# Second attention: the exponentials run two steps ahead, between the extras of a step's halves

## The chip, the cores and the metric

The kernel runs on one core of a Trainium2 chip. The metric is device time in microseconds (us) for one launch. The engines are named as in the profile: PE is TensorE (PEld its weight loads), ACT is ScalarE, DVE is VectorE, POOL is GpSimd, and SP is SyncE, which here only issues DMAs.

## The reference

The reference computes two layers on x (8 batches of 256 tokens, 128 channels) with a context of 1601 rows per batch:

```python
x = x + _L0_xattn_ref(_layernorm(x), ctx_1024, ...)   # 16 heads
x = x + _L0_ffn_ref(_layernorm(x), ...)               # 8 experts, tokens chosen by top-k over all scores
x = x + _L1_xattn_ref(_layernorm(x), ctx_1024, ...)   # the "second attention"
x = x + _L1_ffn_ref(_layernorm(x), ...)               # 6 low-rank routed experts
```

The change lies in the third line only:

```python
def _L1_xattn_ref(x, y, Wq, bq, Wk, bk, Wv, bv, Wr, br):
    Q = x @ Wq + bq;  K = y @ Wk + bk;  V = y @ Wv + bv
    K_hat = cos(K @ Wr + br)
    probs = softmax(Q @ K_hat.T)
    return probs @ V
```

Here y is the context of the batch. The kernel folds Wk and Wr into one matrix. It applies Wv after the product of the probabilities with the context.

## The kernel before

The program is a sequence of four blocks: attention_0, moe_0, attention_1 and ffn_1. The second attention, `attention_1`, takes one batch per stage, so there are 8 stages, c = 0 to 7. Stages 1 to 4 are in a loop that runs twice with two stages in its body; the others are written out. A stage handles 13 chunks of 128 context rows (the last has 65) in 7 steps, two chunks per step. The names in the profile begin with `b_`.

Each engine has its own instruction queue in program order, and semaphores tie the queues together. In step j, PE does the following in each of the two halves k = 0 and 1:

- `pv(j, k)` (L1951): the product of the exponentials of step j with the context chunk.
- `qk(j + 2, k)` (L1853 to L1855 and L1936): the scores two steps ahead. Queries and keys are each split into a high and a low part, so a score takes three products, and a fourth (L1936) subtracts the row maximum. In steps 5 and 6 these are the scores of steps 0 and 1 of the next stage.
- the "extras" of slot 2j + k: single pieces of work that prepare the next two stages or finish the last one.

The extras stand in a hand-written table of 14 slots per stage, which every engine reads with its own part of each item:

```python
COS, K_HI, MAX, SHIFT = [1, 1, 1, 1], [3, 4, 5, 6], [4, 5, 6, 7, 8, 8, 9, 9], 9
TRANSPOSE, ANGLE = [6, 7, 9, 10], [9, 10, 11, 12]
```

The items that the prediction speaks of are these:

- `den` (slot 1, in stages 1 to 7): PE sums the denominators of the previous stage (L1904, L1906), and DVE takes the reciprocal (L2151).
- `cos` (four pieces, all in slot 1): ACT makes the cosine of the angles of the next stage's keys (L2001, a Sin).
- `k_hi` (slots 3 to 6): ACT rounds a piece of the cosines to the high part of the keys (L2013). POOL then makes the low part (L1819).
- `max` (slots 4 to 9): PE makes the products of the high parts of queries and keys (L1899), and DVE reduces them to row maxima (L2136). A product `max` i with i < 4 waits on PE for the piece i of `k_hi`: `pe.wait_ge(k_hi_done, at(it, 8, 4 * s + i + 1))`.
- `proj` (slot 5): PE applies Wv to the previous stage's output (L1910, L1914).
- `cT` and `angle` (slots 6, 7, 9, 10 and 9 to 12): transposed context and the angles for the stage after the next. PE writes them to one of two banks (`b_work`), ACT and DVE empty these (L1994, L2115, L2125), and PE waits for a bank that is still in use.

The exponentials of step j are `exp(it, c, j)` on ACT (L2029). There are four buffers for the scores and four for the exponentials. An `exp` waits for its scores, for the buffer to be free of `pv`, and for POOL's sums of the denominators. For j = 2 in stages 1 to 7 it waits in place of the last for PE's `den` product of this stage (`filled(act, it, ...)`), since that product still reads the buffer. Exp and Sin need different ACT tables, so there is one ACT_TABLE_LOAD (line 2001) ahead of the `cos` pieces and one (line 2029) behind them. Copies (`k_hi`, `cT`) run with either.

Of the kernel before, what the change touches and what calls it, by code (L numbers as in the profile page):

```python
# [31 lines left out]
def at(it, per, first):  # L32

    return first if it is None else it * per + first
# [47 lines left out]
def layer_norm_on_scalar(nc, act, stats, var_ready, std_ready):  # L82

    for g in range(TILES // LN_GROUP):
        var = stats[:, g * LN_GROUP:(g + 1) * LN_GROUP, 1]
        act.wait_ge(var_ready, g + 1)
        nc.scalar.activation(var, var, ACT.Sqrt).then_inc(std_ready, 1)
# [1526 lines left out]
def attention_1(nc, ctx_in, ffn_loads, CT, FT, XS, ident):  # L1614
# [7 lines left out]
    STEPS = (NC + 1) // 2  # L1622
# [6 lines left out]
    def prep_of(c, kind):  # L1629

        return c + 2 if kind in ("cT", "angle") else c + 1
# [57 lines left out]
    with ExitStack() as es:  # L1689
# [51 lines left out]
        def filled(eng, it, use):  # L1741
            eng.wait_ge(bank_full[use % 2], at(it, TURN // 2, use // 2 + 1))
# [4 lines left out]
        def stages(eng, body):  # L1747

            body(None, 0)
            with eng.Fori(0, 2) as it:  # L1750
                for c in (1, 2):
                    body(it, c)
            for c in range(5, STAGES):
                body(None, c)

        def flags(it, c):

            return c > 0, it is not None or c + 1 < STAGES, it is not None or c + 2 < STAGES

        def the_plan(it, c):  # L1760
            return plan(c, *flags(it, c))

        def step_of(it, c, first):
            return at(it, 2 * STEPS, c * STEPS + first)

        def before_in_buffer(it, c, j):

            if j >= 4:
                return step_of(it, c, j - 3)
            return step_of(it, c - 1, (j + 4 if j < 3 else 3) + 1)  # L1770

        def rows_of(j, k):

            return LAST if 2 * j + k == NC - 1 else P

        def chunks_of(j):
            return min(2, NC - 2 * j)


        @block.sync  # L1780
        def _(sp):
            def load(dst, b, loaded):
                sp.dma_start(dst[:, 0:NC - 1, :],
                             ctx_in[b, 0:(NC - 1) * P, :].rearrange("(c p) d -> p c d", p=P)).then_inc(loaded, 16)
                sp.dma_start(dst[0:LAST, NC - 1, :], ctx_in[b, (NC - 1) * P:N, :]).then_inc(loaded, 16)

            def load_for_transposes(it, s):

                sp.wait_ge(c_hi_done, at(it, 8, 4 * s))
                load(c_in[:, :, :], at(it, 2, s), c_in_loaded)  # L1790

            load_for_transposes(None, 1)
            load(c_nat[:, 0, :, :], 0, c_loaded[0])
            load(c_nat[:, 1, :, :], 1, c_loaded[1])

            def body(it, c):
                tail, maxima, angles = flags(it, c)
                if angles:
                    load_for_transposes(it, c + 2)
                if c > 0 and maxima:  # L1800

                    sp.wait_ge(pv_done, step_of(it, c, 0))
                    load(c_nat[:, (c + 1) % 2, :, :], at(it, 2, c + 1), c_loaded[(c + 1) % 2])

            stages(sp, body)
            for dst, src in ffn_loads:
                sp.dma_start(dst, src).then_inc(FT.loaded, 16)
# [178 lines left out]
        @block.scalar  # L1986
        def _(act):
            layer_norm_on_scalar(nc, act, stats, var_ready, std_ready)
            def item(it, c, kind, i, use):
                s = prep_of(c, kind)  # L1990
                if kind == "cT":
                    filled(act, it, use)
                    w = min(4, NC - 4 * i) * P
                    nc.scalar.activation(cT[0][:, i * 512:i * 512 + w], X[:, use % 2, :w], ACT.Copy)\  # L1994
                      .then_inc(c_hi_done, 1)
                elif kind == "cos":
                    w = PIECES[i][1]
                    act.wait_ge(angle_steps, at(it, 24, 12 * s + 3 * i + 3))
                    if s > 0:
                        act.wait_ge(k_lo_done, at(it, 8, 4 * s + i - 3))  # L2000
                    nc.scalar.activation(cosT[:, i, :w], turns[:, i, :w], ACT.Sin, scale=TWO_PI)\  # L2001
                      .then_inc(cos_done, 1)
                elif kind == "frstd":
                    act.wait_ge(f_var, 1)
                    nc.scalar.activation(FT.stats[:, 0:EARLY, 1], FT.stats[:, 0:EARLY, 1], ACT.Sqrt).then_inc(f_std, 1)
                elif kind == "fT":
                    filled(act, it, use)
                    nc.scalar.activation(FT.xT[:, i * 512:(i + 1) * 512], X[:, use % 2, :], ACT.Copy)\
                      .then_inc(bank_free[use % 2], 1)
                elif kind == "k_hi":  # L2010
                    off, w = PIECES[i]
                    act.wait_ge(cos_done, at(it, 8, 4 * s + i + 1))
                    nc.scalar.activation(K[s % 2][0][:, off:off + w], cosT[:, i, :w], ACT.Copy)\  # L2013
                      .then_inc(k_hi_done, 1)

            def exp(it, c, j):
                act.wait_ge(scores_done, step_of(it, c, j + 1))
                if c > 0 or j > 3:
                    act.wait_ge(pv_done, before_in_buffer(it, c, j))


                if j >= 4:
                    act.wait_ge(den_added, at(it, 2 * (STEPS - 2), c * (STEPS - 2) + (j - 4 or 1)))
                elif c > 0 and j == 2:
                    filled(act, it, [u for s in the_plan(it, c) for k, i, u in s if k == "den"][0])
                elif c > 0:
                    act.wait_ge(den_added, at(it, 2 * (STEPS - 2), (c - 1) * (STEPS - 2) + (j + 4 if j < 2 else j)))
                rows, cols = rows_of(j, 0) if chunks_of(j) == 1 else P, chunks_of(j) * S
                nc.scalar.activation(probs[0:rows, j % 4, 0:cols], Sc[0:rows, j % 4, 0:cols], ACT.Exp)\  # L2029
                  .then_inc(probs_done, 1)  # L2030

            def body(it, c):
                tail, maxima, angles = flags(it, c)
                slots = the_plan(it, c)
                for j in range(STEPS):
                    if j + 1 < STEPS:
                        exp(it, c, j + 1)
                    elif maxima:
                        exp(it, c + 1, 0)
                    for slot in slots[2 * j:2 * j + 2]:  # L2040
                        for kind, i, use in slot:
                            item(it, c, kind, i, use)

            def x_high(g):

                act.wait_ge(xT_filled, g + 1)
                nc.scalar.activation(xT[0][:, g * 512:(g + 1) * 512], Sc[:, g, :], ACT.Copy).then_inc(xT_hi_done, 1)

            def queries(g):

                act.wait_ge(q_filled, g + 1)
                nc.scalar.activation(Qf[:, g * 512:(g + 1) * 512], PV[:, g % 2, :], ACT.Identity, bias=b_cols[:, 0:1])\
                  .then_inc(q_done, 1)

            def prologue(wanted):

                for c, kind, i, use in PROLOGUE:
                    if kind == wanted:
                        item(None, c, kind, i, use)

            prologue("cos")
            x_high(0)
            x_high(1)
            prologue("k_hi")
            queries(0)
            x_high(2)
            x_high(3)
            for g in range(1, 4):
                queries(g)
            exp(None, 0, 0)  # L2070
            for c, kind, i, use in NEXT_CONTEXT:
                item(None, c, kind, i, use)
            stages(act, body)


# [406 lines left out]
```

## Time and profile before

| | |
|---|---|
| median of 3 runs | 1980.36 us (1979.5 to 1982.05) |
| profiled execution, own time | 1983.65 us |
| profiled execution, span from first to last instruction | 1981.9 us |
| PE busy in the span | 1863.6 us (94%) |
| ACT busy | 1122.8 us (57%) |
| DVE busy | 1305.1 us (66%) |
| POOL busy | 1208.4 us (61%) |
| mean granted PE clock | 0.981 of full speed |
| first and last start of an exponential of the second attention | 1756.7 and 1941.8 us |
| ACT_TABLE_LOADs at the exponentials (line 2029) | 9, of 1283 ns each |

The shares are averages over the whole program. The second attention is less than a tenth of it, so what its steps wait for has to be read in its own stretch, from about 1755 to 1946 us. PE's busy share there is that of the program, about nine tenths. The rows of PE and PEld name the wait that ended an idle stretch in square brackets.

### The profile page before, as it was taken

The numbers are of one execution on the slowest core, as the hardware profiler recorded it, in microseconds if no ns is written. First come the engines' busy times: TensorE is split into PE (matmuls) and PEld (weight loads), VectorE is DVE, ScalarE is ACT, GpSimd is POOL, SyncE is SP. The second block draws the span as 40 slices with busy tenths as digits, with TensorE's granted clock in tenths as the row PEclk, the third lists the DMA queues.
The fourth block names the chain that finished last, engine by engine and source line by source line (L and its number), as shares of the span: only waits on it lengthen the run. The fifth ranks groups of instructions, "written<-read, shape, count | busy, mean of one in ns | idle before, by whom it ended". The sixth has DMA issues, their size and how long they took to land. (4 is left out here: it accounts for less than half of the span.)

```text
span 1981.9 us, 42217 instructions
## 1 busy us (share of the span) xinstructions
PE 1863.6 (94%) x16013; PEld 1450.3 (73%) x16013; DVE 1305.1 (66%) x3443; ACT 1122.8 (57%) x1616; POOL 1208.4 (61%) x686
## 2 busy tenths in 40 slices
PE   5999999999999999999999999999997899869997
PEld 4777777777777777777777777777765688757775
DVE  6566667667756766676676567666735777867765
ACT  4555555555555555555555555555565799744443
POOL 4666666666666666666666666667775655524441
PEclk9999999999999999999999999999997999979998
DMA  3000000000000000000000000000000221022220
GB/s 103 2 1 18 1 4 18 1 2 4 18 1 1 4 18 2 4 18 2 1 4 18 2 4 2 7 1 7 2 1 22 79 95 64 23 66 67 66 54 22
DMA packets 56413, 41.19 MB, mean 21 GB/s; under 512 B 2516, under 2 KB 53660, under 8 KB 55196
## 3 DMA queue, kind: packets, MB, share of 16 engines
q1 hardware_dynamic: 56220, 38.57, 6.6%
q8 instruction: 127, 2.08, 0.4%
q14 instruction: 66, 0.54, 0.1%
HBM read 37.45 MB, written 1.11 MB: 19 GB/s over the span
## 5 line engine op out<-in xcount | busy, mean ns | idle before, releaser
L598 POOL TENSOR_TENSOR a_den<-a_den,a_probs 128x1024 f32<-128x1024 f32 x352 | 839.2, 2384 | 382.2 <-ACT a_probs L848 381.3
L848 ACT ACTIVATE a_probs<-a_scores,a_mask_col 128x1024 f32<-128x1024 f32 x416 | 464.1, 1116 | 559.1 <-PE a_scores L728 525.2
L964 DVE CUSTOM_DVE_ANT_0 a_work<-a_work,a_mask_row 128x400 f32<-128x400 f32 (+1 forms) x1024 | 567.7, 599 | 211.2 <-PE a_work L638 207.9
L744 PE MATMUL a_pv<-a_probs,a_V 128*64 128x256 f32 x3328 | 405.0, 385 | 0.0
L744 PEld LDWEIGHTS a_pv<-a_probs,a_V 128*64 128x64 f32 x3328 | 220.3, 136 | 125.7 <-issue 24.5
L728 PE MATMUL a_scores<-a_shiftT,a_pick 64*128 64x256 f32 x1664 | 236.7, 276 | 0.0
L728 PEld LDWEIGHTS a_scores<-a_shiftT,a_pick 64*128 64x128 f32 x1664 | 161.3, 186 | 0.0
L964 DVE DVE_READ_ACCUMULATOR2_ANT a_maxes<- 128x1 f32 x1024 | 144.4, 141 | 0.0
L724 PE MATMUL a_scores<-a_Q_hi,a_K_hi 64*128 64x256 f32 x832 | 127.2, 300 | 9.1 <-ACT a_probs L848 9.0
L724 PE MATMUL a_scores<-a_Q_hi,m_K_hi 64*128 64x256 f32 x832 | 128.3, 299 | 6.2 <-issue 3.0
L827 ACT ACTIVATE a_V<-a_work 128x512 f32<-128x512 f32 (+1 forms) x224 | 124.8, 568 | 13.6 <-PE a_work L618 6.1
L616 PE MATMUL a_work<-a_Wv_hi,a_cT_hi 128*128 128x256 f32 x416 | 130.5, 314 | 1.0
L1166 DVE TENSOR_TENSOR m_h_lo<-m_h,m_h_hi 128x512 fp32r<-128x512 f32 x114 | 100.1, 891 | 36.7 <-ACT m_h_hi L1426 36.5
L724 PE MATMUL a_scores<-a_Q_lo,m_K_hi 64*128 64x256 f32 x832 | 120.4, 279 | 0.0
L724 PE MATMUL a_scores<-a_Q_hi,m_K_lo 64*128 64x256 f32 x832 | 119.7, 278 | 0.0
L724 PE MATMUL a_scores<-a_Q_lo,a_K_hi 64*128 64x256 f32 x832 | 118.1, 278 | 0.0
L724 PE MATMUL a_scores<-a_Q_hi,a_K_lo 64*128 64x256 f32 x832 | 117.6, 277 | 0.0
L617 PE MATMUL a_work<-a_Wv_lo,a_cT_hi 128*128 128x256 f32 x416 | 117.3, 282 | 0.0
L618 PE MATMUL a_work<-a_Wv_hi,a_cT_lo 128*128 128x256 f32 x416 | 117.1, 281 | 0.0
L638 PE MATMUL a_work<-a_K_hi,a_Q_hi 64*128 64x400 f32 (+1 forms) x512 | 104.1, 398 | 13.2 <-DVE a_cT_lo L932 10.7
L983 DVE RECIPROCAL a_rden<-a_rden 128x128 f32<-128x128 f32 x128 | 113.0, 921 | 4.0 <-ACT a_rden L833 3.9
L1421 ACT ACTIVATE m_h<-m_up,m_smallT 128x512 f32<-128x512 f32 x144 | 99.3, 689 | 24.5 <-PE m_up L1317 21.2
(386 smaller groups left out, 4107.2 us busy)
## 6 DMA issues: line engine op xcount, KB each, us to landing
m_gate_rows<-gate_scratch SPq DMA_DIRECT2D x8, 1024.0 KB, 4.7
a_c_nat<-in_ctx_dram SPq DMA_DIRECT2D x8, 768.0 KB
b_c_in<-in_ctx_dram SPq DMA_DIRECT2D x8, 768.0 KB
b_c_nat<-in_ctx_dram SPq DMA_DIRECT2D x8, 768.0 KB
m_w_raw<-in_L_ffn_W_dram SPq DMA_DIRECT2D x16, 256.0 KB, 5.0
a_acc<-in_x_dram SPq DMA_DIRECT2D x8, 128.0 KB, 2.2
out_dram<-tokens SPq DMA_DIRECT2D x4, 256.0 KB, 2.3
tokens<-in_x_dram SPq DMA_DIRECT2D x1, 896.0 KB, 9.6
```

Source lines behind the costliest of these rows:

```text
L598: nc.gpsimd.tensor_tensor(total, so_far, probs[:, buffer(c, j), :], ALU.add).then_inc(den_added, 1)
L616: nc.tensor.matmul(out, a[0][:, cols_a], b[0][:, cols_b], start=True, stop=False)
L617: nc.tensor.matmul(out, a[0][:, cols_a], b[1][:, cols_b], start=False, stop=False)
L618: return nc.tensor.matmul(out, a[1][:, cols_a], b[0][:, cols_b], start=False, stop=True)
L638: nc.tensor.matmul(X[:, (use + odd) % BANKS, :w], Q[s % 2][0][rows, first:first + P], K[s % 2][0][rows, p, off:off + w], start=True, stop= ...
L724: nc.tensor.matmul(Sc[:, odd, queries], K[c % 2][left][rows, p, keys], Q[c % 2][right][rows, queries], start=(n == 0), stop=False)
L728: last = nc.tensor.matmul(Sc[:, odd, queries], pick[rows, p, :], shiftT[rows, c % 2, :], start=False, stop=True)
L744: last = nc.tensor.matmul(PV[HD * odd:HD * odd + HD, c % 2, queries], V[:, c % 2, j, h * HD:(h + 1) * HD], probs[:, buffer(c, j), first:fi ...
L827: nc.scalar.activation(V[:, s % 2, 2 * i:2 * i + chunks, :], X[:, bank, :chunks * n].rearrange("p (c n) -> p c n", n=n), ACT.Copy).then_in ...
L848: nc.scalar.activation(probs[:, buffer(c, j), :].rearrange("p (o n) -> p o n", o=2), Sc[:, :, :], ACT.Exp, bias=mask_col[:, c // GROUPS % ...
L964: nc.vector.tensor_tensor_reduce(out=X[:, bank, :w], in0=X[:, bank, :w], in1=mask_row[:, off:off + w], scale=1.0, scalar=-3e38, op0=ALU.ad ...
L983: nc.vector.reciprocal(part, part).then_inc(recip_done, 1)
```

## The change

On ACT alone, the place of the exponentials among the extras changes. Before, step j of the ACT queue was: the exponentials of step j + 1, then the extras of slot 2j, then those of slot 2j + 1. Now it is: the extras of slot 2j, then the exponentials of step j + 2, then the extras of slot 2j + 1. The exponentials of step 1 of stage 0 move into the part ahead of the first stage. The queues of PE, DVE, POOL and SP hold the same instructions in the same order as before.

```diff
                 for j in range(STEPS):
-                    if j + 1 < STEPS:
-                        exp(it, c, j + 1)
+                    for kind, i, use in slots[2 * j]:
+                        item(it, c, kind, i, use)
+                    if j + 2 < STEPS:
+                        exp(it, c, j + 2)
                     elif maxima:
-                        exp(it, c + 1, 0)
-                    for slot in slots[2 * j:2 * j + 2]:
-                        for kind, i, use in slot:
-                            item(it, c, kind, i, use)
+                        exp(it, c + 1, j + 2 - STEPS)
+                    for kind, i, use in slots[2 * j + 1]:
+                        item(it, c, kind, i, use)
...
             exp(None, 0, 0)
+            exp(None, 0, 1)
             for c, kind, i, use in NEXT_CONTEXT:
```

The ACT queue of stage 5 before begins with the exponentials of step 1. `b_cosT` is a cosine, `b_probs` an exponential, `b_K_hi` a key piece, and `b_cT_hi` a transposed context piece:

```order
L2029 ACTIVATE b_probs<-b_scores 128x512
L2001 ACT_TABLE_LOAD
L2001 ACTIVATE b_cosT<-b_turns 128x402
L2001 ACTIVATE b_cosT<-b_turns 128x400 x3
L2029 ACT_TABLE_LOAD
L2029 ACTIVATE b_probs<-b_scores 128x512
L2013 ACTIVATE b_K_hi<-b_cosT 128x402
L2029 ACTIVATE b_probs<-b_scores 128x512
L2013 ACTIVATE b_K_hi<-b_cosT 128x400 x2
L2029 ACTIVATE b_probs<-b_scores 128x512
L2013 ACTIVATE b_K_hi<-b_cosT 128x400
L1994 ACTIVATE b_cT_hi<-b_work 128x512 x2
```

The same place now begins with the exponentials of step 2, since those of step 1 stand at the end of stage 4:

```order
L2029 ACTIVATE b_probs<-b_scores 128x512
L2001 ACT_TABLE_LOAD
L2001 ACTIVATE b_cosT<-b_turns 128x402
L2001 ACTIVATE b_cosT<-b_turns 128x400 x3
L2029 ACT_TABLE_LOAD
L2029 ACTIVATE b_probs<-b_scores 128x512
L2013 ACTIVATE b_K_hi<-b_cosT 128x402
L2013 ACTIVATE b_K_hi<-b_cosT 128x400
L2029 ACTIVATE b_probs<-b_scores 128x512
L2013 ACTIVATE b_K_hi<-b_cosT 128x400 x2
L1994 ACTIVATE b_cT_hi<-b_work 128x512
L2029 ACTIVATE b_probs<-b_scores 128x512
```

The exponentials ahead of the cosines are now those of step 2, and the ones between the second table load and the first key piece are those of step 3. Before, they were those of steps 1 and 2. The number of table loads is the same.

The ACT queue from the part ahead of stage 0 into that stage, before:

```order
L2029 ACT_TABLE_LOAD
L2029 ACTIVATE b_probs<-b_scores 128x512
L1994 ACTIVATE b_cT_hi<-b_work 128x512 x3
L1994 ACTIVATE b_cT_hi<-b_work 128x128
L2029 ACTIVATE b_probs<-b_scores 128x512
L2001 ACT_TABLE_LOAD
L2001 ACTIVATE b_cosT<-b_turns 128x402
```

and now:

```order
L2029 ACT_TABLE_LOAD
L2029 ACTIVATE b_probs<-b_scores 128x512 x2
L1994 ACTIVATE b_cT_hi<-b_work 128x512 x3
L1994 ACTIVATE b_cT_hi<-b_work 128x128
L2029 ACTIVATE b_probs<-b_scores 128x512
L2001 ACT_TABLE_LOAD
L2001 ACTIVATE b_cosT<-b_turns 128x402
```

The exponentials of step 1 stand ahead of the context pieces, and those of step 2, which PE only makes the scores of in step 0, stand ahead of the first cosine.

## Rows read from the trace of the kernel before

**Rows 1.** Windows: first and last of five stage pitches; busy time by engine, clock, DMA.

```profile
core 0: us, PE busy (x) PEld busy (x) DVE busy (x) ACT busy (x) POOL busy (x), PEclk, DMA share, GB/s
1792.41:1815.82 23.41, 21.38 (x128) 17.81 (x126) 17.70 (x35) 11.79 (x21) 10.13 (x9) 1.00 0.27 73
...
1886.09:1909.28 23.19, 21.31 (x126) 17.97 (x125) 17.77 (x36) 11.80 (x21) 10.14 (x9) 1.00 0.14 39
```

**Rows 2.** Waits, 1778 to 1935: total us, times, longest.

```profile
PEld b_pv L1951 <- ACT b_probs L2029: 6.4, 6, 1.1
...
PEld b_work L1899 <- DVE b_cT_lo L2115: 3.6, 6, 0.6
PEld b_work L1888 <- DVE b_cT_lo L2115: 3.5, 6, 0.6
```

**Rows 3.** Timeline of ACT, start of stage 2: start us, us, engine, line, instruction.

```profile
1815.82 0.60 ACT L2029 ACTIVATE b_probs<-b_scores 128x512 f32<-128x512 f32 x1 [2.07 <-PE b_scores L1936]
1816.44 1.28 ACT L2001 ACT_TABLE_LOAD   x1
1817.73 1.83 ACT L2001 ACTIVATE b_cosT<-b_turns 128x402 f32<-128x402 f32 x4
1819.58 1.28 ACT L2029 ACT_TABLE_LOAD   x1
1820.88 0.60 ACT L2029 ACTIVATE b_probs<-b_scores 128x512 f32<-128x512 f32 x1
1821.37 0.54 ACT L2013 ACTIVATE b_K_hi<-b_cosT 128x402 fp32r<-128x402 f32 x1
```

**Rows 4.** Timeline of PE, the same place, steps 0 to 2.

```profile
1817.37 1.03 PE L1904 MATMUL b_work<-b_den,b_ones 128*128 128x256 f32 x4
...
1819.57 0.60 PE L1951 MATMUL b_pv<-b_probs,b_c_nat 128*128 128x256 f32 x2
...
1820.36 0.28 PE L1936 MATMUL b_scores<-b_shift_diag,b_ones_b 128*128 128x256 bf16 x1
1821.53 0.70 PE L1951 MATMUL b_pv<-b_probs,b_c_nat 128*128 128x256 f32 x2 [0.88 <-ACT b_probs L2029]
...
1822.45 0.43 PE L1899 MATMUL b_work<-b_K_hi,b_Qs_hi 128*128 128x402 f32 x1
```

**Rows 5.** Timeline of POOL, the same place.

```profile
1821.98 1.06 POOL L1819 TENSOR_TENSOR b_K_lo<-b_cosT,b_K_hi 128x402 fp32r<-128x402 f32 x1 [1.79 <-ACT b_K_hi L2013]
```

**Rows 6.** Timeline of stage 7, step 0: den product, and exponentials that wait for it.

```profile
1929.68 1.03 PE L1904 MATMUL b_work<-b_den,b_ones 128*128 128x256 f32 x4
...
1931.27 0.60 ACT L2029 ACTIVATE b_probs<-b_scores 128x512 f32<-128x512 f32 x1 [2.60 <-PE b_work L1906]
```

**Rows 7.** Timeline of PE and ACT, stage 0.

```profile
1768.93 0.28 PE L1936 MATMUL b_scores<-b_shift_diag,b_ones_b 128*128 128x256 bf16 x1
...
1771.90 0.54 ACT L2001 ACTIVATE b_cosT<-b_turns 128x400 f32<-128x400 f32 x1 [1.43 <-DVE b_turns L2132]
...
1773.75 0.60 ACT L2029 ACTIVATE b_probs<-b_scores 128x512 f32<-128x512 f32 x1
...
1774.40 0.70 PE L1951 MATMUL b_pv<-b_probs,b_c_nat 128*128 128x256 f32 x2 [3.37 <-ACT b_probs L2029]
...
1775.34 0.43 PE L1899 MATMUL b_work<-b_K_hi,b_Qs_hi 128*128 128x402 f32 x1
```

**Rows 8.** Windows behind two idle stretches of PE; columns as in Rows 1.

```profile
1556.00:1559.00 3.00, 2.58 (x9) 2.07 (x10) 0.62 (x3) 1.32 (x2) 0.00 (x0) 0.71 0.08 22
...
1775.80:1779.00 3.20, 3.20 (x12) 2.69 (x11) 1.15 (x2) 1.34 (x3) 3.20 (x5) 0.50 0.00 0
```

**Rows 9.** Timeline of PE, other idle stretches over 3 us between 1500 and 1560.

```profile
1508.79 0.80 PE L1325 MATMUL m_y<-m_h_hi,m_W_hi 128*128 128x512 f32 x1 [4.46 <-POOL m_h_lo L1166]
...
1556.42 0.33 PE L1391 MATMUL m_route<-ident,m_gate 128*128 128x128 f32 x1 [3.59 <-DVE m_gate L1507]
```

**Rows 10.** Timeline of PE: `max` 5 of stage 0, then `proj`, `max` 1 and `max` 5 of stage 2.

```profile
1783.48 0.45 PE L1899 MATMUL b_work<-b_K_hi,b_Qs_hi 128*128 128x400 f32 x1 [0.33 <-DVE b_cT_lo L2115]
...
1823.72 0.71 PE L1910 MATMUL b_work<-b_bv_row,b_ones 1*128 1x128 f32 x4
...
1824.83 0.42 PE L1899 MATMUL b_work<-b_K_hi,b_Qs_hi 128*128 128x400 f32 x1
...
1830.41 0.45 PE L1899 MATMUL b_work<-b_K_hi,b_Qs_hi 128*128 128x400 f32 x1 [0.33 <-DVE b_cT_lo L2115]
```

## The prediction

> **What bounds the kernel now.** I read the windows first, one for each stage of the second attention. The reader is to see that the stages 1 to 5 follow each other every 23.2 to 23.5 us, with PE busy for 21.3 to 21.5 of these at a granted clock of 1.00 [rows 1]. PE's queue sets the pace and the other engines have slack: ACT is busy for half of a stage. So the change can only matter where PE waits for ACT. I then read the waits. Of those that hold PE back, one is for an exponential: the `pv` of step 2, 6.4 us in six stages, 1.1 us each [rows 2]. The timeline of ACT says why that one is late. Between the exponentials of step 1 (1815.82) and those of step 2 (1820.88) stand a table load, four cosines and a second table load [rows 3]. PE had made its last score of step 3 at 1820.36 and starts the `pv` of step 2 only at 1821.53 [rows 4]. All other waits of PE in a steady stage are for its two work banks, where DVE and ACT answer to PE's own product (the lower two show their size) [rows 2]. No exponential is in them.
>
> **What the change removes.** Exponentials 2 go ahead of the cosines. They cannot go as soon as their scores exist, since they also wait for the `den` product of this stage, which reads their buffer. Stage 7 has no cosines and shows that wait alone: the product begins at 1929.68 and the exponentials at 1931.27, 1.59 us behind [rows 6]. In stage 2 the product begins at 1817.37 [rows 4], so exponentials 2 begin at 1817.37 + 1.59 = 1818.96, not 1820.88, and end at 1819.56. The `pv` of step 2 no longer waits. It starts right behind step 1: the last score product there starts at 1820.36, the one behind it in an unbroken row follows after 0.12, hence 1820.48 and not 1821.53. That is a gain of 1.05 us if nothing behind it is late.
>
> **What it adds.** Something behind it is late. The cosines and both table loads now start behind exponentials 2, and exponentials 3 stand ahead of the first key piece. All of it runs back to back, and rows 3 hold every step of it. From the start of an exponential to the table load 0.62; to the first cosine 1.29; four cosines 1.85; second load 1.30; together 5.06. So exponentials 3 start at 1818.96 + 5.06 = 1824.02. Their scores have been there since 1820.7, so they don't wait. Key piece 0 starts 0.49 later, at 1824.51, and lasts 0.54, to 1825.05. Before, it ended at 1821.91 [rows 3].
>
> PE waits for exactly this piece. Its product `max` 0 stands in step 2 behind the first half (`pv` and scores), and it runs at 1822.45 now [rows 4]. POOL, which waits for the same piece, starts 0.07 behind its end [rows 5], and I take that for PE too: 1825.12. So `max` 0 is late by 1825.12 - 1822.45 = 2.67 us. The same working with the numbers of stage 6 gives 2.74; I take 2.7. This counts the removed wait already, since both times are those of the same product. PE stands still from the end of its first half of step 2 to 1825.12. One half step takes 0.90, so that end is at 1820.48 + 0.90 + 0.16 = 1821.54, and the idle stretch is 3.6 us in place of 1.05.
>
> **What follows behind `max` 0.** Everything else in the stage keeps its distance to `max` 0. Key piece 1 comes 0.43 behind piece 0 and is wanted 2.38 later, by `max` 1 [rows 10]. Exponentials 4 now stand ahead of key pieces 2 and 3. They need a score that PE makes in the half step behind `max` 0 (0.27 for `max` 0 and 0.90 for the half, so about 1.4 with the wait's answer), and piece 2 ends 0.5 + 0.54 later, 2.5 behind `max` 0. It is wanted by `max` 2, which stands a half step behind `max` 1, so at least 2.38 + 0.27 + 0.90 = 3.5 behind `max` 0. Exponentials 5 now stand between the first two context copies. ACT, busy for half of a stage [rows 1], waits there for PE's transposes anyway, so I take no copy as later. At the end of the stage exponentials 0 and 1 of the next one already wait for their scores, and start as before. POOL starts its first key piece 3.1 us late, at 1825.1; its 10.1 us of work in a stage [rows 1] end by about 1835, and the next `den` is at 1817.4 + 23.4 + 2.7 = 1843.5. I count all this at nothing; if the covers are gone, each would cost up to 0.5 us in a stage.
>
> The stages with cosines and a `den` product are 1 to 6: 6 x 2.7 = 16.2 us.
>
> Stage 0 has no `den`. Exponentials 2 could start once their scores are made, 1768.93 + 0.28 + 0.2 = 1769.4. The cosines wait for the angles from DVE, so three of them catch up while the fourth angle arrives; the fourth cosine starts at about 1772.6 in place of 1771.90. Exponentials (now 3, before 2) then start at about 1774.4 in place of 1773.75, key piece 0 directly behind. PE had waited 3.37 us for these exponentials and then done a half step before `max` 0 at 1775.34 [rows 7]. Now the half step is done early and `max` 0 waits for the key piece, to about 1775.6. The two nearly cancel: +0.3 us. Stage 7 has neither cosines nor `max`, and its end waits for the layer norm on DVE: 0.
>
> **The clock.** The reader is to see in rows 7 and 8 what an idle stretch of this length does: PE stood 3.37 us in stage 0, and from 1775.8 to 1779.0 the granted clock was 0.50, the lower level of 1.2 GHz, before it was 1.00 again. The two other such stretches between 1500 and 1560, of 4.46 and 3.59 us [rows 9], were also followed by it; behind the latter the clock was 0.71 over 3 us [rows 8]. The steady stages, with idle stretches of at most 1.1 us, have 1.00 throughout [rows 1]. The price: from `max` 0 to `max` 5 stage 0 took 1783.48 - 1775.34 = 8.14. Stage 2 took 1830.41 - 1822.45 = 7.96, of which `proj` was 1824.83 - 1823.72 = 1.11 [rows 4, 10]. So 8.14 - 6.85 = 1.29 us. The new idle stretches of 3.6 us are in this class, and I expect the drop in five of six: 5 x 1.3 = 6.5 us. Bounds are nothing (no drop) and 6 x 1.6 (half of the 3.20 us at the low level, in every stage) = 9.6.
>
> One rule speaks for more. The rows show table loads of 1.28 us with 1.29 from a load's start to the next activation, and 0.02 between the end of the exponential and the load [rows 3]. The Trainium skill (ScalarE: Activation LUTs, What ACT_TABLE_LOAD costs) adds a drain of about 1.38 us to each switch of set. By that rule, as an estimate from the page's figure, the chain would be 2.76 us longer in each of six stages and the kernel at about 2020 us. The rows have no place for such a drain, so I go by them.
>
> **Sum.** 16.2 + 0.3 + 6.5 = 23.0 us. Against the profiled execution's own time this is 1983.65 + 23.0 = 2006.7. That execution is 3.3 us above the median of the runs, 1980.36, so the median should come to **2003.4 us**. For the range: the delay per stage could be 2.4 (exponentials 2 or the wait for the key piece 0.3 quicker) to 2.9. The low end of one stage set is 6 x 2.4 + 0 = 14.4, hence 1995; the high end 6 x 2.9 + 0.5 + 9.6 = 27.5, hence 2008. I give 1994 to 2009.
>
> **The rivals.**
>
> - *The clock holds.* The idle stretch is the same, but the granted clock stays at 1.00. For it: the stretches fall at other places in time than in stage 0, and `max` 0 is followed by dense work. Against: all three stretches over 3 us that I name had the drop. Time 1980.4 + 16.5 = 1996.9. Chance 0.17.
> - *The key piece isn't the bound, and the change is faster.* Place: `max` 0 in step 2. It decides whether key piece 0 ends before PE arrives at 1821.4. If it did, the 6.4 us [rows 2] would be gained and the 3.37 of stage 0 [rows 7] on top: 1980.4 - 9.8 = 1970.6. For it: exponentials 2 do end 1.9 us earlier. Against: two table loads and four cosines take 4.4 us by themselves and would have to start at 1816.4, ahead of the `den` product. Chance 0.05.
> - *The delay is paid back behind.* PE's later waits for its banks are 3.6 + 3.5 us in the six stages for the context pieces [rows 2]. Were these waits on something that doesn't move with PE, the delay would shrink to 16.2 - 7.1 = 9.1 and, without a clock drop, the time to 1989.8. Against: the banks are emptied in answer to PE's own products. If every small bank wait went too, the kernel might even be unchanged. Chance 0.06, of which 0.02 within 0.2%.
>
> The forecast has 0.72. About 0.2% (4 us) is what a measurement of this kernel can tell from no change. Faster 0.05, same 0.02, slower 0.93.
>
> **What the profile of the changed kernel would show.** Right: stage pitches near 27 us; no wait of `pv` for `b_probs` in stages 1 to 6; in its place a wait of PE's L1899 for ACT's `b_K_hi` L2013, six or seven times, about 3.6 us each; exponentials 2 waiting for L1906; a clock below 1.00 in most of the stages; two table loads per stage as before. Wrong: L1899 doesn't wait for ACT; or the stage pitch is below 25 us; or the exponentials 2 start later than 1.6 us behind the `den` product's start, which would make it still slower.

## The result, and the profile after

The changed kernel takes 2013.57 us (median of 4 runs, 2011.96 to 2014.25), the kernel before 1981.2 us (median of 4 runs, one more than above). The ratio is 1.0150 with a 95% interval of 1.0138 to 1.0162. The change is a loss of 27 to 32 us. The prediction had the direction and the mechanism of the delay, but its time, 2003.4 us, and the top of its range, 2009 us, are too low: it priced the low clock behind PE's new idle stretches at little more than a third of what it cost.

| | before | after |
|---|---|---|
| profiled execution, own time | 1983.65 us | 2014.25 us |
| span | 1981.9 us | 2012.5 us |
| mean granted PE clock | 0.981 | 0.971 |
| `max` 0 of stage 0 to the first scores of stage 7 | 149.7 us | 183.2 us |

Outside that stretch the profiled execution after is 3.0 us shorter than the one before (0.9 ahead of it, 2.1 behind it), so 33.6 us in the stretch become 30.6 in the span.

The windows of two stage pitches after answer to [rows 1]; the third row is a part of stage 1, the fourth the low stretch around `max` 0 of stage 3:

```profile
core 0: us, PE busy (x) PEld busy (x) DVE busy (x) ACT busy (x) POOL busy (x), PEclk, DMA share, GB/s
1800.66:1829.22 28.56, 24.30 (x125) 20.60 (x126) 17.86 (x35) 12.04 (x22) 10.11 (x10) 0.88 0.21 58
1887.86:1916.81 28.95, 24.30 (x125) 20.40 (x126) 17.77 (x35) 12.10 (x22) 10.12 (x10) 0.89 0.21 57
1802.20:1808.80 6.60, 6.60 (x27) 5.73 (x26) 2.17 (x4) 2.04 (x4) 5.96 (x6) 0.50 0.00 0
1856.80:1867.04 10.24, 8.75 (x30) 7.48 (x31) 2.16 (x5) 3.82 (x8) 7.60 (x7) 0.50 0.00 0
```

A stage now takes 28.6 to 29.6 us, over 5 us more than before. The other engines do the same work in it. PE's busy time is longer by about 3 us for the same products, and the clock was 0.88 in place of 1.00. In each of the stages 1 to 6 it was 0.50, which is 1.2 GHz, on end: for 6.8 us in five of them and for 10.2 us in stage 3.

The waits after, 1778 to 1965, answer to [rows 2]:

```profile
PE b_work L1899 <- ACT b_K_hi L2013: 21.1, 6, 3.6
...
ACT b_probs L2029 <- PE b_work L1906: 17.6, 7, 2.6
...
ACT b_probs L2029 <- POOL b_den L1841: 2.8, 3, 2.0
```

The wait of `pv` for exponentials is gone. PE waits six times for the first key piece, 3.5 us each, and once more in stage 0, ahead of this window (3.47 us). The last row is a wait that the prediction didn't have: exponentials 4 wait up to 2.0 us for POOL. PE never waited for these exponentials.

ACT at the start of stage 2 answers to [rows 3]:

```profile
1823.03 0.60 ACT L2029 ACTIVATE b_probs<-b_scores 128x512 f32<-128x512 f32 x1 [2.44 <-PE b_work L1906]
1823.64 1.28 ACT L2001 ACT_TABLE_LOAD   x1
1824.94 1.82 ACT L2001 ACTIVATE b_cosT<-b_turns 128x402 f32<-128x402 f32 x4
1826.78 1.28 ACT L2029 ACT_TABLE_LOAD   x1
1828.07 0.60 ACT L2029 ACTIVATE b_probs<-b_scores 128x512 f32<-128x512 f32 x1
1828.56 0.96 ACT L2013 ACTIVATE b_K_hi<-b_cosT 128x402 fp32r<-128x402 f32 x2
```

PE at the same place answers to [rows 4]:

```profile
1821.53 1.03 PE L1904 MATMUL b_work<-b_den,b_ones 128*128 128x256 f32 x4
...
1825.43 0.28 PE L1936 MATMUL b_scores<-b_shift_diag,b_ones_b 128*128 128x256 bf16 x1
1829.22 0.48 PE L1899 MATMUL b_work<-b_K_hi,b_Qs_hi 128*128 128x402 f32 x1 [3.50 <-ACT b_K_hi L2013]
1829.50 1.05 PE L1951 MATMUL b_pv<-b_probs,b_c_nat 128*128 128x256 f32 x2
...
1831.36 1.22 PE L1910 MATMUL b_work<-b_bv_row,b_ones 1*128 1x128 f32 x4
1832.51 1.22 PE L1914 MATMUL b_work<-b_w_raw,b_outT 128*128 128x128 f32 x4
```

The exponentials ahead of the cosines wait for the `den` product (L1906). The cosines, the second table load and exponentials 3 follow without a break, and PE stands for 3.50 us at L1899. Behind the stop PE's products are slow: the two `pv` products take 1.05 us where they took 0.60, and the two halves of `proj` take 1.22 each where the kernel before has 0.71 [rows 10].

### The profile page after: what moved, and what is told of

Read it like the earlier page. It is cut to its first block and busy times, and to the rows that moved or that the text cites. A ratio compares the mean times of both kernels' runs of the same rounds, so it can differ in the third digit from the quotient of the medians.

```text
span 2012.5 us, 42219 instructions
## 1 busy us (share of the span) xinstructions
PE 1878.8 (93%) x16013; PEld 1464.1 (73%) x16013; DVE 1304.5 (65%) x3443; ACT 1124.5 (56%) x1616; POOL 1208.5 (60%) x686
## 5 line engine op out<-in xcount | busy, mean ns | idle before, releaser
L827 ACT ACTIVATE a_V<-a_work 128x512 f32<-128x512 f32 (+1 forms) x224 | 124.8, 568 | 14.9 <-PE a_work L618 7.4
L1421 ACT ACTIVATE m_h<-m_up,m_smallT 128x512 f32<-128x512 f32 x144 | 99.3, 689 | 24.1 <-PE m_up L1317 21.3
```

What stands on the lines that cost most here:

```text
L827: nc.scalar.activation(V[:, s % 2, 2 * i:2 * i + chunks, :], X[:, bank, :chunks * n].rearrange("p (c n) -> p c n", n=n), ACT.Copy).then_in ...
```

## The experiments

Ratios are to the kernel before, on the same chip.

**e1, the cosines back ahead of exponentials 2.** This asks whether the place of the cosines is all of the loss.

```diff
+                    for kind, i, use in slots[2 * j + 1]:
+                        if kind == "cos":
+                            item(it, c, kind, i, use)
                     if j + 2 < STEPS:
                         exp(it, c, j + 2)
```

(and the cosines left out of the loop behind the exponentials)

> The changed kernel, but in step 0 the four cosines stand ahead of the exponentials of step 2, as before; all other exponentials stay where the change put them. Theory (the cosines and the first key piece behind exponentials 2 are the whole loss): PE's wait for the key piece shrinks from 3.5 us to about 1.6 (cosines start at 1.3 + 1.8 us earlier; exponentials 2 and 3 both stand ahead of the piece, so it comes about 0.5 to 1 us later than before the change), no low clock, stage pitch about 24 us, 1981 to 1988 us. Rival (the early exponentials themselves cost, between the context copies or by their waits for POOL): stage pitch stays over 26 us and the time over 2000 us.

The ratio is 1.0004 (0.9992 to 1.0015). The stage pitch is 23.5 us. Its ACT timeline at the start of stage 2:

```profile
1814.54 1.28 ACT L2001 ACT_TABLE_LOAD   x1
1815.84 1.82 ACT L2001 ACTIVATE b_cosT<-b_turns 128x402 f32<-128x402 f32 x4
1817.68 1.28 ACT L2029 ACT_TABLE_LOAD   x1
1818.97 1.09 ACT L2029 ACTIVATE b_probs<-b_scores 128x512 f32<-128x512 f32 x2
1819.95 0.97 ACT L2013 ACTIVATE b_K_hi<-b_cosT 128x402 fp32r<-128x402 f32 x2
```

The first key piece comes right behind exponentials 2 and 3, and PE's wait for exponentials 2 is back, 0.9 us. It waits for no key piece; my 1.6 us for that was wrong, since PE's stop for exponentials 2 already gives ACT the time. Every other exponential of this kernel stands where the change put it, so those moves are worth nothing that can be told from the kernel before (its interval allows 0.15% at most). The whole loss comes from exponentials 2 going ahead of the cosines, together with what that pushes back.

**e2, PE kept busy during the wait.** This splits the loss into delay and clock. Ahead of the wait for the first key piece:

```diff
+                    if i == 0 and c >= 0 and 26:
+                        for _ in range(26):
+                            nc.tensor.matmul(Sc[:, 1, 0:S], Wq[0][:, :], xT[0][:, 0:S], start=True, stop=True)
```

> The changed kernel, and PE makes 26 products of 128x256 that nothing reads (into a score buffer that is free) while it waits for the first key piece, 0.12 us each, 3.1 us of the 3.5. Theory (half of the loss is the low clock behind the idle stretch): the first max product starts no earlier, at 26 us stage pitch, the granted clock is 1.00 in the stages, and the time is 1981.2 + 16.5 = about 1998 us. Rival (the slow matmuls behind the stretch come from something else in step 2, such as ACT and POOL traffic at that time): clock still 0.5 to 0.6 there, time 2013 us or over.

1998.69 us, ratio 1.0075 (1.0051 to 1.0099). A whole stage and its first part:

```profile
1825.35:1851.40 26.05, 24.56 (x151) 21.01 (x152) 17.77 (x35) 12.13 (x22) 10.12 (x10) 1.00 0.24 64
1825.35:1833.00 7.65, 7.31 (x45) 5.96 (x45) 3.66 (x7) 3.62 (x8) 7.57 (x8) 1.00 0.00 1
```

The pitch of this stage is 26.05 us, with a clock of 1.00; the same pitch of the kernel before is 1845.95 - 1822.45 = 23.50 us. Over the stages 1 to 5 the difference is 2.6 to 2.7 us. That is what a stage loses by the late key piece alone. The rest, up to 28.6 to 29.6 us, goes with the low clock. The rival that something else slows the products there falls: the same products at the same place in the ACT and POOL work run at full speed.

**e2b and e2c, fewer such products.** The same edit with 13 and with 6.

> The same with 13 unread products, idle stretch 1.9 us. With e3 (idle 1.6 us, clock 1.00 in stages 1 to 6) and e6 (idle 2.2 us, clock low in four of six stages) on either side: mostly 1.00, 1998 to 2003 us. If the small proj products behind the stretch matter by themselves, the clock drops more often here than in e6, which had moved them: 2003 us and over.

> The changed kernel with 6 unread products ahead of the wait for the first key piece, so PE stands idle for 2.8 us and the stage waits just as long. If the low clock goes by idle time alone in a graded way: the clock drops in some stages, about 2005 to 2010 us. If 2.8 us is as bad as 3.5: 2014 us. If a shorter idle stretch already holds the clock: 1998 us.

With 6 products PE stands 2.80 us, with 13 it stands 1.96 us. The times are the same, 2012.02 us (1.0148, 1.0129 to 1.0166) and 2012.06 us (1.0144, 1.0127 to 1.0161). Both keep the low clock in all six stages. For 13 products, PE's timeline at the stop of stage 2, and the window behind it:

```profile
1831.19 0.51 PE L1902 MATMUL b_work<-b_K_hi,b_Qs_hi 128*128 128x402 f32 x1 [1.96 <-ACT b_K_hi L2016]
...
1831.19:1839.00 7.81, 7.81 (x30) 6.66 (x31) 2.06 (x4) 2.02 (x5) 7.53 (x7) 0.56 0.01 2
```

I had expected most of the gain of e2 at 1.96 us, and there was none. So stops well below the 3 us that I had drawn from the trace before can cost the clock. The drop also came more often than in e6 below (six stages of six, against four of six behind 2.2 us), where `proj` doesn't stand behind the stop; that is the outcome that I had tied to `proj`.

In stages 3 and 4 of both kernels the low level lasted only 3.4 us, in the others 6.8. Stage 3 with 13 products:

```profile
1860.28 0.45 PE L1902 MATMUL b_work<-b_K_hi,b_Qs_hi 128*128 128x402 f32 x1 [1.96 <-ACT b_K_hi L2016]
...
1862.19 1.22 PE L1917 MATMUL b_work<-b_w_raw,b_outT 128*128 128x128 f32 x4
...
1862.15:1865.56 3.41, 3.41 (x14) 3.06 (x13) 0.91 (x2) 1.11 (x3) 3.41 (x5) 0.50 0.00 0
```

Half of `proj` (L1917 here) ran in this low stretch, and in stage 4 1.6 of its 2.0 us (1889.05 to 1891.07, low from 1889.46). Both stretches stayed short.

**e3, the first key piece directly behind the cosines.** The `k_hi` 0 item moves ahead of the second table load and of exponentials 3.

```diff
                     for kind, i, use in slots[2 * j + 1]:
+                        if (kind, i) == ("k_hi", 0):
+                            continue
                         item(it, c, kind, i, use)
+                        if (kind, i) == ("cos", 3):
+                            item(it, c, "k_hi", 0, None)
```

> The changed kernel, but the first key piece stands directly behind the cosines, ahead of the second table load and of exponentials 3. Theory: PE waits 1.7 us for it in place of 3.5 (1.30 for the load and 0.5 for the exponentials less), so 6 x 1.8 = 11 us less; with idle stretches of 1.7 us the clock mostly holds: 2013.6 - 11 - about 12 = about 1990 us. If the clock falls as before: about 2003 us. Rival (max product 0 doesn't set the pace, but exponentials 3 or 4 do): unchanged, 2013 us.

1988.80 us, ratio 1.0020 (1.0010 to 1.0029). PE waits 1.6 us, the pitch is 24.1 us, and the clock is 1.00 from stage 1 until late in stage 6. The first row is behind `max` 0 of stage 2. The others are of stage 6, step 5, where PE waits once more and the clock falls for 3.4 us:

```profile
1821.84:1829.00 7.16, 6.83 (x43) 5.76 (x44) 3.22 (x6) 5.29 (x9) 7.09 (x7) 1.00 0.01 3
...
1927.82 0.36 PE L1853 MATMUL b_scores<-b_Qs_hi,b_K_hi 128*128 128x256 f32 x1 [1.39 <-issue]
...
1928.04:1931.45 3.41, 3.41 (x14) 2.86 (x14) 0.46 (x3) 0.60 (x1) 0.00 (x0) 0.50 0.03 5
```

One copy of 0.5 us in another place is worth some 25 us, by the shorter stop and by the clock that it no longer costs. That shows that the key piece sets the pace in the changed kernel.

**e4, the first `max` products later.** The table of the changed kernel, `MAX = [6, 6, 7, 7, 8, 8, 9, 9]`.

> The changed kernel, but the max products 0 to 3 stand in slots 6, 6, 7, 7 in place of 4 to 7, so PE meets the wait for the first key piece a step later. Theory: that wait goes; PE now waits at the pv of step 3 for exponentials 3, which end at 1824.6 while PE arrives at 1820.5 + 0.9 + 0.9 + 1.1 = 1823.4, so 1.2 us; stage pitch 23.5 to 24.5 us by the banks of the max products, no low clock, 1983 to 1990 us. Rival (two steps ahead is bad wherever the max products stand): over 2000 us.

1987.93 us, ratio 1.0025 (1.0016 to 1.0035). PE waits for no key piece but at the `pv` of step 3 for exponentials 3:

```profile
1826.07 0.70 PE L1951 MATMUL b_pv<-b_probs,b_c_nat 128*128 128x256 f32 x2 [0.82 <-ACT b_probs L2029]
...
1827.00 0.61 PE L1899 MATMUL b_work<-b_K_hi,b_Qs_hi 128*128 128x402 f32 x2
```

The pitch is 24.3 us with a clock of 1.00. So two steps ahead is not what costs most: this kernel is 0.25% slower than the one before. It is bad where `max` 0 stands so early that PE meets it before the block of cosines is done.

**e6, `proj` inside the stop.** `proj` in slot 4 of the table in place of 5.

> The changed kernel, but the item proj (1.1 us of small products) stands in slot 4, ahead of the first max product and so inside PE's idle stretch, in place of slot 5 behind it. Theory (the low clock lasts 6.8 us in stages 1 to 6 and 3.4 in stage 0 because the small proj products run in it): the delay falls by 1.1 us a stage, and the low stretch shrinks to about 3.4 us, 1.3 less: 2013.6 - 6 x 2.4 = about 1999 us. Rival (its length doesn't depend on what runs in it): only 6 x 1.1 less and still 6.8 us at the low level, 2007 us.

2005.57 us, ratio 1.0114 (1.0080 to 1.0148); the four runs lie at 2000.6 and 2001.8, and at 2009.3 and 2009.9 us. PE's stop is 2.2 us. In the profiled run the clock fell in four of six stages. Two neighbours:

```profile
1827.60:1835.00 7.40, 7.08 (x37) 6.09 (x37) 2.90 (x5) 3.53 (x7) 7.36 (x7) 0.77 0.02 3
1853.83:1861.00 7.17, 6.35 (x38) 5.21 (x39) 3.82 (x7) 3.92 (x8) 7.17 (x7) 1.00 0.00 0
```

The same stop, ahead of the same work, has the drop in one stage and not in the next. The test was meant for the length of the low stretch, which was 3.4 us in three of the four stages and 6.8 us in one. But it changed the stop's length too, so it is inconclusive for that.

**e7, `proj` behind the slow stretch.** `proj` in slot 7 in stages 1 to 6, with the stop left at 3.5 us.

> The changed kernel, but in stages 1 to 6 the item proj stands in slot 7 in place of slot 5: the idle stretch of PE stays 3.5 us, while the 1.1 us of small products are no longer in the first 3.4 us behind the first max product. Theory (the small products in the slow stretch are what keeps the clock low for 6.8 us in place of 3.4): low level 3.4 us in each stage, as in stage 0, and 6 x 1.3 us less than the changed kernel: about 2006 us. Rival (what runs in the slow stretch doesn't matter): 6.8 us at the low level and 2014 us.

2010.03 us, ratio 1.0139 (1.0121 to 1.0157). The low clock now lasts 3.4 us in four of the six stages, is absent in stage 1, behind a stop of 3.51 us, and lasts 6.8 us in stage 2, all of it ahead of `proj`. Stage 1 from `max` 0, and stage 4 from `max` 0:

```profile
1800.31:1811.00 10.69, 9.52 (x55) 7.42 (x55) 6.16 (x12) 3.91 (x8) 8.79 (x8) 1.00 0.00 0
...
1883.31:1887.00 3.69, 3.69 (x15) 3.21 (x15) 1.15 (x2) 1.74 (x4) 3.69 (x4) 0.59 0.00 0
1887.00:1891.00 4.00, 3.54 (x23) 2.85 (x23) 1.93 (x4) 1.19 (x2) 3.92 (x5) 0.95 0.00 0
```

The pitch of a stage like stage 4 is 27.6 to 27.7 us, so the drop costs 1.6 us there, against 2.5 to 3.5 in the changed kernel. In the profiled runs the theory holds in direction: with `proj` out of the way the slow stretch is half as long in four stages of six. But stage 2 has the long one without `proj`, and e2b and e2c have the short one with it, so `proj` is not all that sets the length. The gain in time is less than I expected, 2010 in place of 2006 us, the profiled run is the fastest of the four (2006.81 us), and the intervals of the two ratios overlap. So this rests on the traces and not on the times.

**e9 to e11, towards a version better than both.** e9 is the kernel before with the fourth angle in slot 13 of the table. e10 has the order of e1 in stages 1 to 7; in stage 0 exponentials 2 go ahead of the cosines, and key pieces 0 and 1 directly behind these. e11 is both.

> The kernel before, with one number of the table changed: the fourth angle stands in slot 13 in place of 12, behind the scores of step 1 of the next stage, so exponentials 1 start 0.55 us earlier against PE's work. The fourth cosine can't start before DVE has its angle, so exponentials 2 come at most 0.35 us earlier: 0.3 us of PE's 1.05 us wait goes in each of 5 stages, 1 to 2 us or 0.1% faster. Rival: the banks or DVE give it back, no change.

> Exponentials two steps ahead, with the cosines ahead of exponentials 2 in stages 1 to 7 (as in e1), but in stage 0, which has no den product, exponentials 2 ahead of the cosines and key pieces 0 and 1 directly behind these, ahead of the second table load. Theory: in stage 0 PE waits 1.5 us for key piece 0 in place of 3.4 us for exponentials, and no longer for piece 1 (1.05 us in e3): the first max product of stage 0 is 2 to 2.9 us earlier, and the time 2 to 4 us below the kernel before, 0.1 to 0.2%. Rival (stage 0 then waits for exponentials 3, as long): no change.

> Both of the last two: the gains add, 3 to 6 us or 0.15 to 0.3% below the kernel before, if both theories hold.

The ratios are 0.9995 (0.9986 to 1.0005), 0.9989 (0.9980 to 0.9998) and 0.9989 (0.9980 to 0.9998). In e9 PE's wait for exponentials 2 shrinks from 0.9 to 0.7 us and the pitch to 23.2 us, as expected, but that is within the measurement. In e10 `max` 0 of stage 0 comes 1.8 us earlier, counted from the first `max` product ahead of the stages; a second stop behind it leaves 1.0 us of this at `max` 0 of stage 1:

```profile
1772.16 0.42 PE L1899 MATMUL b_work<-b_K_hi,b_Qs_hi 128*128 128x402 f32 x1 [1.57 <-ACT b_K_hi L2013]
...
1774.45 1.22 PE L1951 MATMUL b_pv<-b_probs,b_c_nat 128*128 128x256 f32 x2 [0.78 <-ACT b_probs L2029]
```

e10 is faster than the kernel before by 0.1%, with an interval that only just leaves out no change; as one of three such trials it is weak evidence. The gains of e9 and e10 didn't add up in e11.

## Why the prediction was wrong in size

- **PE's wait for exponentials 2 goes.** Right. They start 1823.03 - 1821.53 = 1.50 us behind the `den` product's start; I had 1.59.
- **The key piece becomes the bound, 2.7 us later in each of six stages.** Right. The stop is 3.50 to 3.56 us (3.6 forecast). With the clock held (e2) the stretch of the table above is 1938.84 - 1774.30 = 164.5 us, 14.9 more than before. The execution before had itself lost 1.3 us to the clock behind `max` 0 of stage 0 (7.39 us from there to `max` 4, against 6.12 in e1, where the clock held), which e2 had not. So the delay is 16.2 us, as in the sum.
- **Stage 0 is even.** Right: from the first `max` product ahead of the stages to the one of stage 0 it is 1774.44 - 1748.27 = 26.17 us, and 1775.34 - 1749.25 = 26.09 before; 0.3 more was forecast.
- **Everything else at nothing.** Right for the time: e1 has the other moves without a loss, and the 16.2 us of e2 leave nothing for them. But the cover of POOL was thinner than told: exponentials 4 waited for its sum.
- **The clock.** This step failed. Its term was 5 x 1.3 = 6.5 us with an upper bound of 9.6, and it measured 183.2 - 164.5 = 18.7 us in the stretch, 17.4 us above what the execution before lost there. The drop came in six of six stages where five were expected, and it cost 2.5 to 3.5 us a stage in place of 1.3, since the low level lasted 6.8 us, and 10.2 in one stage, in place of the 3.4 of stage 0. I took the price from stage 0, the only one with both a stop and a drop. But stage 0 has no `proj`. In stages 1 to 6 its small products stand right behind the stop, and e7 shows the slow stretch at half its length in four stages where they are moved out. They are a part of the reason and not shown to be all of it: what sets the length of the low level in a given stage stays open. The upper bound had the length of the low level fixed at that of stage 0, and so it bounded nothing.
- **The rule on table loads.** The trace after agrees with the trace before: 0.01 to 0.02 us between the end of an activation and the load, 1.29 to 1.30 us from the load's start to the next activation. It does not agree with the drain of about 1.38 us that the Trainium skill (ScalarE: Activation LUTs, What ACT_TABLE_LOAD costs) adds to each switch; the measured rows decide.
- **The rivals.** "The clock holds" is what e2 makes by hand, but not what the change does. It was priced at 16.5 us over the kernel before; e2 is 14 us over it (1998.69 against 1984.64 us on the same chip). The other two had no part in it.

The forecast of 23.0 us is 16.5 for the delay and stage 0, which stand, and 6.5 for the clock, where some 17 were due, together about the 33.6 us that the stages took longer.

## What to carry to other kernels

When work is pulled ahead in one engine's queue, list what it is pulled past, and ask of each passed instruction who waits for it and when: here four cosines, two table loads and a copy of 0.5 us, on which PE waits in the middle of a step. A new stop of PE costs the delay that it brings and then the clock behind it; here the second part was as large as the first. Take the price of the clock from a stop that has the same work behind it, and treat one such case as one case and not as a bound.

## What the runs showed of the hardware

- The granted clock fell behind stops of PE of 1.96, 2.2, 2.8 and 3.5 us, and did not behind those of 1.6 us in stages 1 to 6 of e3. There is no length in these rows that decides. The kernel before has a drop behind a stop of 1.40 us, ahead of its first stage, which the prediction did not name, and e3 has one behind 1.39 us late in stage 6. In the other direction the clock stayed at 1.00 behind 3.51 us in stage 1 of e7. The stop of 3.37 us in stage 0 was followed by the low level in the execution before and by 1.00 in that of e1, with the same work of PE behind it.

```profile
1754.84 0.39 PE L1853 MATMUL b_scores<-b_Qs_hi,b_K_hi 128*128 128x256 f32 x1 [1.40 <-DVE b_shift_diag L2146]
...
1755.24:1758.65 3.41, 3.41 (x18) 3.05 (x18) 0.00 (x0) 0.60 (x1) 0.00 (x0) 0.50 0.00 0
...
1775.34:1782.40 7.06, 6.73 (x35) 5.71 (x35) 2.90 (x5) 2.70 (x6) 7.06 (x7) 0.76 0.00 0
```

```profile
1774.77:1782.00 7.23, 6.48 (x41) 5.36 (x41) 3.99 (x7) 3.96 (x8) 7.23 (x7) 1.00 0.00 0
```

The first rows are of the kernel before, the last is of e1; its window and the last one before both begin with `max` 0 of stage 0. What decides between them stays open.

- The low level lasted 3.4 us in stage 0, and 6.8 us (once 10.2) in stages 1 to 6 of the changed kernel, with the small products of `proj` in it. In e7, with `proj` later, it lasted 3.4 us in four stages. The Trainium skill says of the clock gate (TensorE: Matmul & The Clock Gate, Part 1: The HAM clock gate) that the slow level is the default and that activity releases it. These stages fit that, but the short low stretches of e2b and e2c, with half of `proj` and more in them, show that `proj` alone does not tell the length.
- Cutting the stop from 3.5 to 1.96 us by unread products, with the key piece as late as before, gained nothing (e2b), since the clock was lost all the same; filling it to 0.4 us gained 15 us (e2).
